# An attention and expert kernel: its order of work turned by part of a step, zeros stored later, and the loads of turned probabilities issued by ScalarE

## The diff under test

All five engines get another order within a step. On TensorE the output product stands at the end of the step of its values product instead of in the next step, the queries are made ahead of the scores of tile 2, and the two small score tiles change places. On VectorE the low output part and the maxima come ahead of the `stat2`, `norm2`, `statx` and `normx` steps, and the blocks of tiles 3 and 2 are turned at the end of a step for the unit m-1 instead of at the head of the next one. ScalarE normalises two tiles at the head of its step. Some entries of `BESIDE` move. The zeros are stored in the steps 8, 10, ... of the pipeline instead of ahead of it, one piece at a time, and SyncE's transfers of x, rows and sums stand in other steps. `load_moved` moves from SyncE to ScalarE, behind `output_high(m - 4)`.

```diff
@@ -308,11 +308,11 @@
-        BESIDE = {(1, 0): ("v", 0, 0), (1, 2): ("k", 1), (2, 0): ("v", 0, 1), (4, 2): ("v", 1, 0),
-            (5, 2): ("v", 1, 1), (6, 2): ("k", 2), (7, 0): ("gu", 0, 0), (7, 2): ("x2t", 0), (8, 2): ("k", 3),
-            (9, 0): ("rt", 0), (9, 2): ("gu", 0, 1), (10, 0): ("sd", 0), (10, 2): ("gu", 0, 2),
-            (11, 1): ("rt", 1), (11, 2): ("x2t", 1), (12, 0): ("gu", 1, 0), (12, 2): ("mt", 0),
-            (13, 0): ("tx", 0), (13, 1): ("gu", 1, 1), (13, 2): ("mt", 1), (14, 0): ("gu", 1, 2),
+        BESIDE = {(0, 1): ("v", 0, 0), (0, 2): ("k", 1), (2, 0): ("v", 0, 1), (4, 0): ("k", 2),
+            (4, 2): ("v", 1, 0), (5, 2): ("v", 1, 1), (7, 1): ("rt", 0), (7, 2): ("x2t", 0), (8, 2): ("k", 3),
+            (9, 1): ("gu", 0, 1), (9, 2): ("gu", 0, 0), (10, 1): ("sd", 0), (10, 2): ("gu", 0, 2),
+            (11, 1): ("rt", 1), (11, 2): ("x2t", 1), (12, 0): ("mt", 1), (12, 2): ("mt", 0),
+            (13, 0): ("tx", 0), (13, 1): ("gu", 1, 1), (13, 2): ("gu", 1, 0), (14, 0): ("gu", 1, 2),
             (14, 2): ("tx", 1), (15, 0): ("sd", 1), (15, 2): ("k", 0)}
@@ -324,8 +324,8 @@
-        RING_ORDER = (("b", 0, 2), ("b", 2, 1), ("s", 1, 1), ("v", 0, 5), ("s", 0, 1), ("s", 2, 0), ("b", 3, 1),
-                      ("b", 1, 1), ("s", 3, 0))
+        RING_ORDER = (("b", 2, 1), ("s", 0, 1), ("v", 0, 5), ("s", 1, 1), ("b", 3, 1), ("s", 2, 0), ("b", 0, 1),
+                      ("s", 3, 0), ("b", 1, 1))
@@ -437,7 +437,7 @@
...
             next_use(*step)
-        for m in range(N + 7):
+        for m in range(N + 6):
             for k, j, back in RING_ORDER:
@@ -628,20 +628,21 @@
...
-            sp.wait_ge(zero_made, 1)
-            zero_left, per, n0 = 2 * SUMROWS - NT, ZERO_PER, NT
-            while zero_left:
-                m = min(per, zero_left)
+            zeros = [(n, min(ZERO_PER, 2 * SUMROWS - n)) for n in range(NT, 2 * SUMROWS, ZERO_PER)]
+            zeros = [(n + a, c) for n, m in zeros for a, c in ((0, m // P * P), (m // P * P, m % P)) if c]
+            def store_zeros(k):
+                n, m = zeros[k]
+                if k == 0:
+                    sp.wait_ge(zero_made, 1)
+                    sp.dma_start(table[NT:NT + 1, :], zero_f[0:1, 0:ROW]).then_inc(dma_zero, 16)
                 if m >= P:
-                    m = m // P * P
-                    sp.dma_start(sums[n0:n0 + m, :].rearrange("(p r) e -> p r e", p=P),
+                    sp.dma_start(sums[n:n + m, :].rearrange("(p r) e -> p r e", p=P),
                                  zero_f[:, 0:E].rearrange("p (o e) -> p o e", o=1).to_broadcast([P, m // P, E])
...
                 else:
-                    sp.dma_start(sums[n0:n0 + m, :], zero_f[0:m, 0:E]).then_inc(dma_zero, 16)
-                n0 += m
-                zero_left -= m
-            sp.dma_start(table[NT:NT + 1, :], zero_f[0:1, 0:ROW]).then_inc(dma_zero, 16)
+                    sp.dma_start(sums[n:n + m, :], zero_f[0:m, 0:E]).then_inc(dma_zero, 16)
             def store_x2(b):
@@ -677,14 +678,6 @@
...
-            def load_moved(pair, half):
-                sp.wait_ge(dma_raw[half], 16 * NQD * (2 * pair + 2 if half else pair + 1))
-                if pair:
-                    sp.wait_ge(values_in, products(2 * pair - 1 - half, 0))
-                sp.dma_start(plain(pt_l[half][:]).rearrange("p a r w -> p a (r w)"),
-                             moved[half][pair % 2].rearrange("a b j r w -> (b j) a (r w)")
-                             ).then_inc(dma_turned[half], 16)
             def x_to_add(b):
@@ -698,32 +691,32 @@
...
             sp.dma_start(xio[:], x_rows[1]).then_inc(dma_x, 16)
+            ZERO_AT = 8
             for m in range(N + 4):
...
                         load_piece(n)
-                if 1 <= b < 8 and h == 0:
+                if ZERO_AT <= m < ZERO_AT + 2 * len(zeros) and m % 2 == 0:
+                    store_zeros((m - ZERO_AT) // 2)
+                if 2 <= b < 9 and h == 0:
+                    store_rows(b - 2)
+                if 1 <= b < 8 and h == 1:
                     x_to_add(b)
...
                     store_ffn(b - 2, 1)
-                if 1 <= b < 8 and h == 6:
+                if 1 <= b < 8 and h == 7:
                     store_x2(b - 1)
-                if 1 <= b < 7 and h == 8:
+                if 1 <= b < 7 and h == 7:
                     next_x(b)
-                if 1 <= b < 7 and h == 12:
+                if 1 <= b < 7 and h == 11:
                     store_ffn(b - 1, 0)
-                if 1 <= b < 8 and h == 15:
-                    store_rows(b - 1)
-                if m % 2:
-                    if by_dma(m - 1):
-                        store_moved(m - 1)
-                    if by_dma(m - 2):
-                        load_moved((m - 2) // 2, 0)
+                if m % 2 == 0:
                     if by_dma(m):
                         store_moved(m)
-                    if by_dma(m - 1):
-                        load_moved((m - 1) // 2, 1)
+                if m % 2:
+                    if by_dma(m):
+                        store_moved(m)
                     if by_dma(m):
@@ -1037,28 +1030,28 @@
...
             def step(m):
-                beside(m - 2, 0)
-                if has(m - 6):
-                    project_out(m - 6)
                 beside(m - 1, 2)
                 if has(m - 1):
-                    scores(m - 1, 1)
+                    scores(m - 1, 0)
                 if has(m - 5):
...
                 if has(m - 1):
-                    scores(m - 1, 0)
+                    scores(m - 1, 1)
+                beside(m - 1, 3)
                 if has(m):
                     scores(m, 2)
-                beside(m - 1, 3)
-                beside(m - 1, 1)
+                beside(m - 1, 0)
                 if has(m):
                     scores(m, 3)
-            for m in range(N + 7):
-                if m == 6:
+                beside(m - 1, 1)
+                if has(m - 5):
+                    project_out(m - 5)
+            for m in range(N + 6):
+                if m == 5:
                     pe.wait_ge(*low_made(4))
@@ -1229,6 +1222,15 @@
...
                                    ).then_inc(turned_high_made, 1)
+            def load_moved(u):
+                half, pair = half_of(u), u // 2
+                act.wait_ge(dma_raw[half], 16 * NQD * (2 * pair + 2 if half else pair + 1))
+                if pair:
+                    act.wait_ge(values_in, products(2 * pair - 1 - half, 0))
+                act.dma_start(plain(pt_l[half][:]).rearrange("p a r w -> p a (r w)"),
+                              moved[half][pair % 2].rearrange("a b j r w -> (b j) a (r w)")
+                              ).then_inc(dma_turned[half], 16)
@@ -1330,38 +1332,38 @@
...
                 if has(m - 1):
-                    exponentials(m - 1, 0)
-                if m - 1 == 0:
-                    split(DVE_FIRST + NWO)
-                if m - 1 == 1:
-                    split(DVE_FIRST + NWO + 1)
-                if has(m - 1):
+                    normalise(m - 1, 3)
                     normalise(m - 1, 2)
+                    exponentials(m - 1, 1)
+                if ends_batch(m - 5) and m - 5 < N - 1:
+                    y_out((m - 5) // NQ)
                 taken_out(m - 1, 3)
...
                 taken_out(m - 1, 0)
-                if has(m - 1):
-                    exponentials(m - 1, 1)
-                taken_out(m - 1, 1)
-                taken_out(m, 2)
                 if has(m):
...
                 split_at(m)
+                taken_out(m - 1, 1)
+                taken_out(m, 2)
                 if has(m - 4):
...
                         turned_high(n, j)
+                if by_dma(m - 2):
+                    load_moved(m - 2)
                 if m - 3 == 0:
...
                 if has(m):
-                    normalise(m, 3)
-                if ends_batch(m - 4) and m - 4 < N - 1:
-                    y_out((m - 4) // NQ)
-            for m in range(N + 5):
+                    exponentials(m, 0)
+                if m == 0:
+                    split(DVE_FIRST + NWO)
+                if m == 1:
+                    split(DVE_FIRST + NWO + 1)
+            for m in range(N + 6):
                 step(m)
@@ -1789,34 +1791,33 @@
...
             def step(m):
-                taken_out(m - 2, 1)
-                if by_dma(m - 2):
-                    blocks(m - 2, 3)
-                    blocks(m - 2, 2)
-                taken_out(m - 1, 2)
                 if has(m - 2):
                     inverses(m - 2, 0)
-                if has(m - 1):
-                    maxima(m - 1, 1)
-                quiet_step(m - 2, 2)
+                taken_out(m - 1, 2)
                 if has(m - 1):
...
                 if has(m - 1):
+                    maxima(m - 1, 1)
                     inverses(m - 1, 1)
...
                         turned_low(n, j)
+                quiet_step(m - 8, 0)
+                if picks(m - 4):
+                    pick(*picks(m - 4))
```

(33 more changed lines are left out.)

## The program it belongs to

```python
def _L0_attn_ref(x, wq, bq, wkv, bkv, wo):
    q = (x @ wq + bq).reshape(b, t, G, QPG, D).transpose(0, 2, 3, 1, 4)
    kv = (x @ wkv + bkv).reshape(b, t, G, 1, 2 * D).transpose(0, 2, 3, 1, 4)
    k, v = (kv[..., :D], kv[..., D:])
    q, k = q + pe, k + pe
    scores = jnp.einsum('bgqtd,bgksd->bgqts', q, k) / math.sqrt(D)
    scores = jnp.where(causal, scores, -jnp.inf)
    probs = jax.nn.softmax(scores, axis=-1)
    out = jnp.einsum('bgqts,bgksd->btgqd', probs, v).reshape(b, t, G * QPG * D)
    return out @ wo
...
x = x + _layernorm(attention(_layernorm(x)))
x = x + _layernorm(experts(_layernorm(x)))   # top 6 of 64, at most 64 tokens each, plus a shared expert
```

## Baseline

| | |
|---|---|
| time, median of 3 runs | 1369.96 us (1369.81 to 1373.04) |
| the profiled execution: its own time, its span | 1370.99 us, 1369.2 us |
| busy TensorE / VectorE / ScalarE / GpSimd | 89% / 75% / 69% / 69% |
| mean busy share of the DMA engines in the hardware queues | 60.1% |
| chain that ended last | TensorE 49%, VectorE 17%, DMA 11%, GpSimd 7% |
| loads `pt_l<-turned` | 63 of 896 KB, 4.8 us to landing; 63 of 384 KB, 3.6 us |
| stores `turned<-raw` | 504 of 112 KB, 2.1 us to landing; 252 of 96 KB, 2.5 us |

### Its profile

The page is one execution under the profiler, slowest core; times in us unless marked ns, Lnnn a source line. Parts: engine busy times, 40 slices in busy tenths (PEclk is TensorE's granted clock), DMA queues, the critical chain, the costliest instruction groups (busy, mean ns, idle before and its releaser), DMA issues.

```text
span 1369.2 us, 27054 instructions
## 1 busy us (share of the span) xinstructions
PE 1222.8 (89%) x8250; PEld 1090.0 (80%) x8250; DVE 1020.6 (75%) x3198; ACT 949.8 (69%) x2267; POOL 940.5 (69%) x991
## 2 busy tenths in 40 slices
PE   7798999999999898999999899999998987898950
PEld 6788888998898798898889789988987976754520
DVE  6677797868778878688788977697889875653437
ACT  6687777877777777787777678776776873543424
POOL 3598787678766676678676767686667762746646
PEclk9999999999999999999999999999999999999985
DMA  8766565565556554666465555655465658989969
GB/s 296 222 163 168 175 176 165 162 187 165 172 162 178 162 159 130 188 176 191 137 189 164 170 169 171 179 161 158 131 196 152 172 177 260 282 254 276 298 153 295
DMA packets 232800, 258.08 MB, mean 188 GB/s; under 512 B 19953, under 2 KB 213458, under 8 KB 232658
## 3 DMA queue, kind: packets, MB, share of 16 engines
q1 hardware_dynamic: 225506, 243.25, 60.1%
q0 software_dynamic: 7152, 13.11, 4.7%
HBM read 147.22 MB, written 109.06 MB: 187 GB/s over the span
## 4 chain that ended last, share of the span: by engine, by line
PE 49%; DVE 17%; DMA 11%; POOL 7%; issue 6%; SPq 4%; ACT 4%; DVEq 0%; POOLq 0%; ACTq 0%
PE bank_t L801 13%; PE bank_s L801 12%; PE bank_o L801 10%; PE bank_y L801 8%; PE bank_f L801 5%; DMA turned<-raw 4%; POOL pt_l L2056 2%; DMA ffn_sums<-dsum,idx_s 2%; DVE prob L1580 2%; DVE raw L1599 2%; DMA xio<-in_x 2%; SPq L676 2%; DVE stat L1504 2%; DMA pt_l<-turned 2%; DMA fb<-ffn_sums 1%
## 5 line engine op out<-in xcount | busy, mean ns | idle before, releaser
L2056 POOL TENSOR_TENSOR pt_l<-pt_l,pt_h 128x768 fp32r<-128x768 f32 x189 | 381.4, 2033 | 83.3 <-ACT pt_h L1230 82.9
L1209 ACT ACTIVATE prob<-prob,negmax 128x384 f32<-128x384 f32 (+3 forms) x512 | 280.8, 549 | 1.4 <-DVE negmax L1580 1.4
L1599 DVE STREAM_TRANSPOSE raw<-prob 128x512 f32<-128x512 f32 x504 | 234.0, 491 | 39.7 <-DMA turned<-raw 39.6
L2035 POOL TENSOR_TENSOR q_l<-q_sum,q_h 128x128 fp32r<-128x128 f32 x254 | 182.7, 741 | 69.5 <-ACT q_h L1189 68.4
L2048 POOL TENSOR_TENSOR prob<-prob,rinv 128x256 f32<-128x256 f32 (+1 forms) x256 | 127.4, 510 | 147.9 <-DVE rinv L1588 147.7
L1216 ACT ACTIVATE prob<-prob,rinv 128x512 f32<-128x512 f32 (+1 forms) x256 | 168.8, 659 | 43.6 <-DVE rinv L1588 43.4
L801 PE MATMUL bank_o<-pt_h,v_h 128*128 128x256 f32 x633 | 182.7, 289 | 11.1 <-POOL pt_l L2056 10.9
L1230 ACT ACTIVATE pt_h<-pt_l 128x768 fp32r<-128x768 f32 x189 | 165.3, 907 | 29.3 <-DMA pt_l<-turned 29.3
L801 PE MATMUL bank_y<-wo_h,o_h 128*128 128x256 f32 x508 | 147.9, 291 | 42.2 <-DVE o_l L1617 42.0
L801 PE MATMUL bank_o<-pt_l,v_h 128*128 128x256 f32 x633 | 180.3, 285 | 0.0
L801 PE MATMUL bank_o<-pt_h,v_l 128*128 128x256 f32 x633 | 179.9, 284 | 0.0
(11 more groups left out here) (485 smaller groups left out, 3575.8 us busy)
## 6 DMA issues: line engine op xcount, KB each, us to landing
turned<-raw SPq DMA_DIRECT2D x504, 112.0 KB, 2.1
pt_l<-turned SPq DMA_DIRECT2D x63, 896.0 KB, 4.8
turned<-raw SPq DMA_DIRECT2D x252, 96.0 KB, 2.5
pt_l<-turned SPq DMA_DIRECT2D x63, 384.0 KB, 3.6
w_gu<-in_w_in SPq DMA_DIRECT2D x64, 352.0 KB
w_dn<-in_w_out SPq DMA_DIRECT2D x64, 160.0 KB
xio<-in_x SPq DMA_DIRECT2D x16, 512.0 KB, 4.6
token_table<-rows SPq DMA_DIRECT2D x8, 640.0 KB, 5.0
```

The lines of the kernel that those rows point to most:

```text
L1209: act.activation(p_, p_, ACT.Exp, bias=negmax[:, r, i:i + 1], scale=-1.0, accum_out=rsum[:, r, i:i + 1]).then_inc(exp_made[i], 1)
L1599: dve.transpose(o_[:, slot_of(i, 0)::-2] if i else o_[:, 1:2], prob[:, r, tri[i]:tri[i + 1]].rearrange("p (j b c) -> p j b c", b=NQD, c=QD ...
L2035: pool.tensor_tensor(l_[:, cols], sum_of(step)[:, cols], plain(h_)[:, cols], ALU.subtract).then_inc(pos_low, 1)
L2056: pool.tensor_tensor(low, plain(low), plain(pt_h[half][:, :, :, w]), ALU.subtract).then_inc(turned_low_made, 1)
```

## A guess before measuring

The prediction took TensorE to set the pace in the pipeline, with only its idle time to be had. It summed 1370 - 18 (order) - 4 (late zeros) + 2 (ScalarE's issues) = 1350 us, range 1330 to 1374.

## On the chip

New time over old: 1.0079, so slower.

The kernel became slower: 1381.1 us (median of 7 runs, 1375.3 to 1388.6) against 1370.6 us before, a ratio of 1.0079, 95% interval 1.0054 to 1.0104. The profiled execution took 1375.3 us, the shortest of the seven, so its trace shows only part of the loss (span 1373.4 us against 1369.2).

What follows compares the result with a forecast made beforehand.

Steps and rivals of the forecast that it cites:

- TensorE sets the pace, so only its idle time can be won: Pipeline: TensorE busy 189.9 of 200 us, same matmuls after, so only about 52 us idle over 1040 us to win.
- The new order takes the norm out of TensorE's way; 18 us won of 27 possible: Norm, once a batch: GpSimd's 2.42 and VectorE's 1.42 us leave TensorE's path, 3.8 us seven times, 27 us; 18 counted.
- Late zeros give back 4 us at the start: Start: SyncE spends 12.02 us issuing zeros before the first turned stores; later zeros return about 4 of 7.7 us idle.
- ScalarE's loads cost 2 us, since a quarter of its time is free: Pipeline: ScalarE takes on 126 issues of 0.38 us, 48 us, with a quarter of its time free; 2 us charged.
- the strongest way to the other side: ScalarE stands at each load until stores land; 0.4 us reaches TensorE in 126 units, 50 us, giving 1398; slower 0.17.

## Review

### Why the prediction was wrong

The main cause: ScalarE, which takes its work in order, now issues the loads of turned probabilities and stands at them until the stores have landed, and behind that stand lie the two normalised tiles that the next stores are made from. With the loads alone put back on SyncE the kernel took 1340.0 us, against 1381.1 us with them on ScalarE and 1370.6 us before. So the loads cost 41 us and turned a gain of 30 into a loss of 10.5. The clock is no rival: from 60 to 1100 us the granted clock of TensorE was 0.99 in the kernel before, in the changed one and in the one with the loads back on SyncE, so at the upper of its two levels for nearly all of that time.

Point by point:

- *TensorE sets the pace, so only its idle time can be won.* This held for the kernel before. With the new order TensorE is about as busy (190.9 of 200 us with the order alone, 189.9 before), but its share of the chain that ended last is 27% instead of 49%, so other engines come to hold it up. In the changed kernel it is 21%, TensorE is busy for 186.5 of 200 us, and a loop of store, landing, ScalarE's stand, normalising and turning sets the pace.
- *The new order takes the norm out of TensorE's way; 18 us won of 27 possible.* The wait was the right one, and its size was got from a misreading. The prediction took TensorE to be dry for 8.8 us at a norm, since the chain has no matmul from 614.0 to 622.9 us; but TensorE was busy for 7.18 us of that, and idle for 1.66. What it had to win was 37.1 us of waits for the low output part in 19 pieces. With the new order alone, zeros and loads as before, that wait fell to 1.7 us and the kernel took 1343.1 us, a gain of 27 us (ratio 0.9796, 0.9771 to 0.9820). Some of the wait did come back elsewhere, as the prediction allowed for: TensorE's wait for the low part of the probabilities rose from 2.6 to 20.1 us. These two rows leave 18 us; where the rest of the 27 us comes from stays open. That the gain equals the 27 us counted as possible, seven times 3.8, is luck: at that norm TensorE was idle for 1.66 us, not for 3.8 or more.
- *Late zeros give back 4 us at the start.* With the zeros alone put late in the kernel before, they did: the low output part of unit 6 (a unit is one head of one batch) came 3.3 us earlier. But the zeros then lie among the stores of turned probabilities, for which the prediction had no term: from 85 to 165 us the 96 KB stores landed in 3.5 us in the median instead of 2.0, and by unit 13 nothing was left (160.5 us against 160.3). The ratio was 0.9984 (0.9962 to 1.0006), so the term is nothing that can be told from zero.
- *ScalarE's loads cost 2 us, since a quarter of its time is free.* This is the step that failed: 41 us. Free time on average says nothing about a wait in a fixed place. The prediction named the stand as the strongest way to the other side, 0.4 us for each of 126 units and 50 us in all; the loads cost 0.33 us a unit, and the stand by itself 0.16. It should have been in the sum: for the loads of every second unit the wait is for blocks that VectorE turns last in its step, and the profile before had a price for it, 2.1 us from the issue of a 112 KB store to its landing, and 94.3 us from 60 to 1100 us that SyncE's queue stood for these landings.

How the 41 us divide, by medians whose ratios are known to some 2 to 6 us either way: with ScalarE standing for the same landings but issuing nothing, and SyncE making the loads, the kernel took 1360.0 us, 20 more than without the stand. With a small DMA issued in that place and no stand it took 1346.4 us, 6 more; with both, 1366.1 us. With the loads left on ScalarE but moved behind the two normalised tiles it took 1353.0 us, and ScalarE's wait for the stores fell from 75.0 to 18.0 us: it is the place of the stand, ahead of what the next stores need, that costs most.

The other 15 us come only with the real loads on ScalarE, and their cause is not settled. One part can be estimated. The issue of a load takes 0.37 us of ScalarE, that of the small stand-in 0.20, so 126 loads take 21 us more of it; the stand-ins took 25 us and cost 6, and at that price 21 us would cost some 5, an estimate. VectorE's wait for stores to land, before it may turn the next blocks, does not settle the rest. It was 28.5 us in the changed kernel and 6.7 and 7.1 us in the two runs in which ScalarE stands and SyncE loads; but it was 25.6 us in the kernel before, 24.4 with the loads moved (1353.0 us), 17.8 in the changed kernel with the zeros stored early (1378.0 us) and 13.4 with the loads on SyncE (1340.0 us), so it does not go with the time. Nor did the stores land later: from 200 to 1000 us those of 112 KB took 2.0 us in the median in the changed kernel, and as long with stand and small DMA on ScalarE. These two traces lie close together: the changed kernel's is of its fastest execution (1375.3 us) and the other's of its slowest (1371.5 us), so they show little of the 15 us.

The Trainium skill, "DMA: Bandwidth & Descriptors", "Issuing engines are not separate DMA queues", says that DMAs started by ScalarE, SyncE or GpSimd all run on the same 16 DMA engines and interleave, and that starting them on several engines saves only the time that the sequencer takes to start them. The traces agree in so far as the 896 KB loads landed in 4.8 us in the median from either queue.

### What to carry to other kernels

Before a DMA moves to a compute engine's queue, write down what it waits for, when that is ready in the step, and which instructions of that engine stand behind it: if one of them feeds what the DMA waits for next, a loop is closed, and the engine's free time does not pay for it. If it must be there, put it behind the instructions that feed the next transfer; here that was worth 28 of 41 us. A stretch of the chain without an engine's instructions does not show that the engine is idle; ask for its busy time in that stretch before its idle time is counted as a gain. And judge a change of several parts by its parts: this one held a gain of 27 us, a nothing, and a loss of 41 us.

### What the hardware showed that was not expected

- 126 DMAs of 64 bytes, issued by ScalarE without a wait, 0.20 us each, cost 6 us of the whole (1340.0 to 1346.4 us), though ScalarE was busy for only 70% of the span in that run.
- In the run with the loads on SyncE, that queue stands 95.2 us for landings, and the kernel takes 1340.0 us, while 64.8 us of the same standing on ScalarE cost 20 us: what a wait cost here was set by what is queued behind it.
- Zeros written in pieces of 1 MB slowed what went beside them: from 85 to 165 us the 96 KB stores landed in 3.2 us in the median and the 384 KB loads in 5.2 us, against 2.3 and 3.4 us in the same kernel with the zeros stored early; with the zeros alone put late in the kernel before it was 3.5 and 4.0 us, against 2.0 and 3.3.
